# Query rows of a graph layer as three bf16 parts kept in DRAM, and a ring of twenty gathered steps

## The diff under test

The query rows go to a separate buffer. ScalarE rounds them to bf16, GpSimd subtracts, ScalarE rounds the rest, and GpSimd subtracts again, so that three bf16 parts sum to the fp32 value exactly. These steps follow each other one tile apart; ScalarE stores the parts in DRAM six tiles behind. During the table stage ScalarE's queue loads them back into the slots, which grow to 384 fp32 elements and are allocated only then. In the edge stage the transposed one-hot is bf16, and each product with query rows is three bf16 matmuls. To make room, the ring of gathered steps falls from 24 to 20, and the broadcast rows from three chunks to two halves of one chunk. Chunk buffers go from 3 to 5, the ring of weighted values from 3 to 4, and the clearing of semaphores, with its barrier, moves from before the table stage to after it.

```diff
-RING = 3
+RING = 5
+KVR = 20
+WR = 4
+QP = 3
+PITCH = QP * D // 2
+QL = 5
...
+class Lagged:
+    def __init__(self, g, j, lag):
+        m = 2 * g.off + j - lag
+        self.n, self.turn = 2 * GU * g.k + m, g.k + m // (2 * GU)
+        self.pos, self.half = m % (2 * GU), m % GU
+
+    def there(self):
+        return not isinstance(self.n, int) or 0 <= self.n < NT
...
                 dve.wait_ge(s_g[0], n + 1)
-                dve.tensor_tensor(c.slots[:, ds(n + 1, 1), 0:D].rearrange("p a d -> p (a d)"),
-                                  pqk[0:P, 0:D], bias[:, 0, :], ALU.add)
+                wait(dve, s_rest, n - GU + 1)
+                dve.tensor_tensor(qf[:, Lagged(g, j, 0).half, :], pqk[0:P, 0:D], bias[:, 0, :], ALU.add).then_inc(s_qf, 1)
...
+            def q_rest(g, j):
+                t = Lagged(g, j, 2)
+                if t.there():
+                    pool.wait_ge(s_hi, t.n + 1)
+                    wait(pool, s_lo, t.n - GU + 1)
+                    pool.tensor_tensor(qr[:, t.half, :], qf[:, t.half, :], qp[:, t.pos, 0, :], ALU.subtract).then_inc(s_rest, 1)
+
+            def q_low(g, j):
+                t = Lagged(g, j, 4)
+                if t.there():
+                    pool.wait_ge(s_mid, t.n + 1)
+                    pool.tensor_tensor(qp[:, t.pos, 2, :], qr[:, t.half, :], qp[:, t.pos, 1, :], ALU.subtract).then_inc(s_lo, 1)
...
+            def q_high(g, j):
+                t = Lagged(g, j, 1)
+                if t.there():
+                    act.wait_ge(s_qf, t.n + 1)
+                    wait(act, s_qo[t.pos], 16 * t.turn)
+                    act.activation(qp[:, t.pos, 0, :], qf[:, t.half, :], ACT.Copy).then_inc(s_hi, 1)
+
+            def q_middle(g, j):
+                t = Lagged(g, j, 3)
+                if t.there():
+                    act.wait_ge(s_rest, t.n + 1)
+                    act.activation(qp[:, t.pos, 1, :], qr[:, t.half, :], ACT.Copy).then_inc(s_mid, 1)
+
+            def store_q(g, j):
+                t = Lagged(g, j, 6)
+                if t.there():
+                    act.wait_ge(s_lo, t.n + 1)
+                    act.dma_start(q_d[ds(t.n * P, P), :], qp[:, t.pos, :, :].rearrange("p a d -> p (a d)")
+                                  ).then_inc(s_qo[t.pos], 16)
...
+        @block.scalar
+        def _(act):
+            act.wait_ge(s_in, 16 * (4 * (GC + 1) + 1))
+            q_rows = q_d.rearrange("(g t p) d -> g p t d", t=NT // QL, p=P)
+            for g in range(QL):
+                for lo, hi in ((0, 112), (112, P)):
+                    act.dma_start(c.slots[lo:hi, 1 + g * (NT // QL):1 + (g + 1) * (NT // QL), :].bitcast(BF16),
+                                  q_rows[g, lo:hi, :, :]).then_inc(st.q_in[min(g, 1)], 16)
...
-        kv = sb("kv", [EP, RING, SPC, 2, ROW])
+        kv = sb("kv", [EP, KVR, 2, ROW])
         idx = sb("idx", [EP, RING, T], I32)
-        rb = sb("rb", [128, RING, SPC, EG], BF16)
+        rb = sb("rb", [128, 2, SPC // 2, EG], BF16)
         oh = sb("oh", [EP, OR, 2, P])
-        ohT = sb("ohT", [P, OR, 2, EP])
+        ohT = sb("ohT", [P, OR, 2, EP], BF16)
...
             def gather(k):
                 for s in range(SPC):
-
-                    wait(pool, S["weighted"], (k.c - RING) * SPC + s + 1)
+                    r = k.place(s, KVR)
+
+                    wait(pool, S["weighted"], k.c * SPC + s - KVR + 1)
...
                 wait(pe, S["prod"], q - 1)
                 for j in range(2):
-                    m = pe.matmul(pq[s % 2][0:EP, j * D:(j + 1) * D], ohT[:, s % OR, j, :],
-                                  c.slots[:, ds(n + 1, 1), 0:D].rearrange("p a d -> p (a d)"), start=True, stop=True)
+                    for part in range(QP):
+                        m = pe.matmul(pq[s % 2][0:EP, j * D:(j + 1) * D], ohT[:, s % OR, j, :],
+                                      c.slots[:, ds(n + 1, 1), part * D // 2:(part + 1) * D // 2]
+                                      .rearrange("p a d -> p (a d)").bitcast(BF16), start=part == 0, stop=part == QP - 1)
                 m.then_inc(S["query_rows"], 1)
```

More of the change, by code:

```diff
@@ L122, in _ @@
                                base=0, pattern=[[-1, 128]], channel_multiplier=1)
[L124 to L128, removed]
 class Consts:
@@ L137, in __init__, with add_slots @@
         self.lane = sb("lane", [128, 1])
-        self.slots = sb("slots", [P, NT + 1, SLOT])
         self.mixmat = sb("mixmat", [128, KC, D])
+    def add_slots(self, ctx, nc):
+        self.slots = ctx.enter_context(nc.sbuf_tensor("slots", [P, NT + 1, PITCH], F32))
+class Lagged:
[5 more added lines that the diff above has]
+        return not isinstance(self.n, int) or 0 <= self.n < NT
 class Group:
@@ L171, in group_bodies, with node_phase @@
         body(Group(0, g))
-def node_phase(nc, c, used, x, w, kv_d, s1_d, qm_d):
+def node_phase(nc, c, used, x, w, kv_d, s1_d, qm_d, q_d):
     with ExitStack() as ctx:
@@ L199, in node_phase @@
         s1 = sb("s1", [P, 2, D])
+        qf = sb("qf", [P, GU, D])
+        qr = sb("qr", [P, GU, D])
+        qp = sb("qp", [P, 2 * GU, QP, D], BF16)
         eq = sb("eq", [P, 2, D])
@@ L235, in node_phase @@
         s_qk = sem("qk_taken")
+        s_qf, s_hi, s_rest, s_mid, s_lo = (sem(n) for n in ("q_made", "q_high", "q_rest", "q_middle", "q_low"))
+        s_qo = [sem(f"q_out{b}") for b in range(2 * GU)]
         s_vs = sem("vs_taken")
@@ L301, in _ @@
                     sp.wait_ge(s[b], 16 * (NT // 2))
+            for b in range(2 * GU):
+                sp.wait_ge(s_qo[b], 16 * ((NT + 2 * GU - 1 - b) // (2 * GU)))
         @block.vector
@@ L458, in body @@
                     with_bias(g.plus(1), 0)
+                for j in range(2):
+                    q_low(g, j)
+                    q_rest(g, j)
             reciprocal_root(Group(0, 0))
@@ L464, in _ @@
             mixq(NT - 1, 1, NGR - 1)
+            for n in range(NT, NT + 4):
+                q_low(Group(0, n // 2), n % 2)
+                q_rest(Group(0, n // 2), n % 2)
         @block.scalar
@@ L489, in body @@
                         keep_turned(n + 1, 1 - j)
+                    q_high(g, j)
+                    q_middle(g, j)
+                    store_q(g, j)
                     act.wait_ge(s_eqr, n + 1)
@@ L499, in _ @@
             group_bodies(act, body)
+            for n in range(NT, NT + 6):
+                q_high(Group(0, n // 2), n % 2)
+                q_middle(Group(0, n // 2), n % 2)
+                store_q(Group(0, n // 2), n % 2)
             def keyexp(k, b):
@@ L604, in within, with place, lap @@
         return not isinstance(self.c, int) or low <= self.c < high
-    def place(self, s):
-        return (self.off * SPC + s) % RING
+    def place(self, s, ring):
+        return (self.off * SPC + s) % ring
+    def lap(self, s, ring):
+        return RING * SPC // ring * self.i + (self.off * SPC + s) // ring
     def step(self, s):
@@ L621, in chunk_bodies, with chunk_turns @@
         body(Chunk(0, c))
-    turns = (NCH - 2 * RING) // RING
-    with eng.Fori(1, turns + 1) as i:
+    turns = NCH // RING - 1
+    with eng.Fori(1, turns) as i:
         for u in range(RING):
             body(Chunk(i, u))
-    for c in range(RING * (turns + 1), NCH + 2):
+    for c in range(RING * turns, NCH + 2):
+        body(Chunk(0, c))
+def chunk_turns(eng, body):
+    for c in range(RING):
+        body(Chunk(0, c))
+    with eng.Fori(1, NCH // RING - 1) as i:
+        for u in range(RING):
+            body(Chunk(i, u))
+    for c in range(NCH - RING, NCH):
         body(Chunk(0, c))
@@ L642, in __init__, with step_tables @@
         self.tile = sb("tile", [1, NSTEP], I32)
+        self.q_in = [ctx.enter_context(nc.semaphore(f"e_query_in{b}")) for b in range(2)]
         self.row_d = nc.dram_tensor("step_rows", (NSTEP, EG), BF16, kind="Internal").ap()
-def step_tables(nc, c, st, src, dst):
+def step_tables(nc, c, used, st, src, dst, q_d):
     with ExitStack() as ctx:
@@ L653, in sem @@
         def sem(name):
-            return ctx.enter_context(nc.semaphore("t_" + name))
+            used.append(nc.alloc_semaphore("t_" + name))
+            return used[-1]
         raw = sb("raw", [GP, 4, GC, EG], I32)
@@ L717, in _ @@
             cnt = Count(dve, s_v)
+            dve.memset(c.slots[:, 0, 0:SLOT], 0.0)
             dve.memset(ones[:, :], 1.0)
@@ L843, in edge_phase @@
         scale = sb("scale", [P, H])
-        wv = sb("wv", [EP, RING, 2, SLOT])
+        wv = sb("wv", [EP, WR, 2, SLOT])
         pq = [ps(f"pq{b}") for b in range(2)]
@@ L860, in edge_phase @@
         RBO = RB0
-        s_gath = [[sem(f"rows_in{r}_{s}") for s in range(SPC // 2)] for r in range(RING)]
+        s_gath = [sem(f"rows_in{r}") for r in range(KVR // 2)]
         names = ("idx_staged", "gather_go", "onehot", "onehotT", "query_rows", "prod", "scored",
@@ L867, in edge_phase @@
         S = {n: sem(n) for n in names}
-        s_rb = [sem(f"steprows_in{r}") for r in range(RING)]
+        s_rb = [sem(f"steprows_in{r}") for r in range(2)]
```

(42 more changed lines are left out.)

## What the kernel has to compute

```python
q = (x @ Wq + bq).reshape(n, H, D); k = ...; v = ...
alpha = jnp.sum(q[dst] * k[src], axis=-1) / jnp.sqrt(D)
m = jax.ops.segment_max(alpha, dst, num_segments=n)
ex = jnp.exp(alpha - m[dst])
denom = jax.ops.segment_sum(ex, dst, num_segments=n)
out = jax.ops.segment_sum((ex / (denom[dst] + 1e-16))[..., None] * v[src], dst, num_segments=n)
```

## The kernel as it stood

| what | value |
|---|---|
| time, median of 3 runs | 2703.62 us (2701.97 to 2707.28) |
| the profiled execution | 2709.7 us, span 2708.0 us |
| busy over the span: PE, DVE, ACT, POOL | 2154.4, 2079.9, 1316.1, 1423.1 us |
| node stage, 0 to 450 us with the tables: PE, DVE, ACT, POOL | 376.15, 255.19, 91.00, 112.22 us busy |
| edge stage, 540 to 1640 us: PE, DVE, ACT, POOL | 876.19, 1020.55, 770.61, 709.74 us busy |
| DMA in the same stretches | 0.30 and 0.68 of the engines' time, 99 and 196 GB/s |
| gather of key and value rows | 880 issues, 3.9 us from issue to landing (median) |
| first table instruction, first load of the edge stage | 361.49 us, 417.60 us |

### Its profile

One profiled execution on the slowest core, in us unless ns is written; L12 is line 12 of the kernel. 1 busy time (PEld: TensorE's weight loads), 2 busy tenths in 40 slices (PEclk: granted clock), 3 DMA queues, 4 the chain that ended last, 5 costly groups with the idle time before them and its releaser, 6 DMA issues. The chain is left out here.

```text
span 2708.0 us, 50917 instructions
## 1 busy us (share of the span) xinstructions
PE 2154.4 (80%) x8980; PEld 1468.0 (54%) x8981; DVE 2079.9 (77%) x6467; ACT 1316.1 (49%) x4776; POOL 1423.1 (53%) x1563
## 2 busy tenths in 40 slices
PE   7999856777877878777787778748999998388980
PEld 3444533555554555555554555537888887266760
DVE  5766436999999999999999999936878887344546
ACT  2222301767766776667766677733434343122320
POOL 2333006766666666666666666314767777244440
PEclk9999976999999999999999999978999999699995
DMA  3333106876667666666666667342222222233338
GB/s 124 119 116 118 37 27 201 234 208 193 192 195 205 201 186 195 197 199 194 190 196 198 194 190 206 104 125 83 73 62 68 67 76 59 64 94 95 102 86 290
DMA packets 196244, 390.09 MB, mean 144 GB/s; under 512 B 41501, under 2 KB 113453, under 8 KB 196065
## 3 DMA queue, kind: packets, MB, share of 16 engines
q0 software_dynamic: 97024, 259.51, 34.1%
q1 hardware_dynamic: 89962, 120.95, 13.8%
q10 hardware_dynamic: 9079, 7.96, 0.9%
HBM read 326.99 MB, written 61.11 MB: 143 GB/s over the span
## 5 line engine op out<-in xcount | busy, mean ns | idle before, releaser
L899 POOL DMA_INDIRECT e_kv<-kv_rows,e_idx x880 | 861.0, 978 | 503.9 <-ACT e_wv L1081 229.0
L1081 ACT ACTIVATE e_wv<-e_kv,e_ex 128x65 f32<-128x65 f32 x3520 | 872.0, 337 | 127.0 <-PE e_pa L1144 123.9
L1134 PE MATMUL e_pq<-slots,e_ohT 125*128 x1760 | 506.2, 412 | 70.1 <-DVE e_ohT L931 51.9
L1144 PE MATMUL e_pa<-e_wv,e_oh 128*125 128x260 f32 x1760 | 504.7, 410 | 13.7 <-ACT e_wv L1081 4.4
L1134 PEld LDWEIGHTS e_pq<-slots,e_ohT 125*128 125x128 f32 x1760 | 321.3, 198 | 222.4 <-issue 186.9
L943 DVE TENSOR_TENSOR e_prod<-e_pq,e_kv 128x512 f32<-128x512 f32 x440 | 297.9, 677 | 71.3 <-issue 52.3
L1144 PEld LDWEIGHTS e_pa<-e_wv,e_oh 128*125 128x125 f32 x1760 | 302.6, 192 | 77.9 <-ACT e_wv L1081 14.1
L949 DVE TENSOR_REDUCE e_score<-e_prod 128x8 f32<-128x512 f32 x440 | 297.4, 676 | 5.0 <-issue 3.2
L1843 POOL DMA_INDIRECT expert_rows<-m_y,m_dest x108 | 127.8, 1183 | 188.7 <-DVE m_y L1925 181.6
L964 DVE SCALAR_TENSOR_TENSOR slots<-slots,e_keep,e_pa 125x260 f32 x440 | 208.8, 475 | 13.9 <-PE e_pa L1144 7.5
L1697 PE MATMUL d_pffn<-d_W,d_fT 128*125 128x256 f32 x800 | 191.4, 389 | 0.0
(11 more groups left out here) (292 smaller groups left out, 3327.5 us busy)
## 6 DMA issues: line engine op xcount, KB each, us to landing
e_rb<-step_rows SPq DMA_DIRECT2D x55, 512.0 KB, 5.4
e_kv<-kv_rows,e_idx POOLq DMA_INDIRECT x880, 3.9
m_tk<-token_rows SPq DMA_DIRECT2D x108, 126.0 KB
kv_rows<-n_kv SPq DMA_DIRECT2D x50, 252.0 KB
f_ya<-expert_rows SPq DMA_DIRECT2D x25, 448.0 KB
n_xt<-in_x_dram SPq DMA_DIRECT2D x25, 250.0 KB
skip_rows<-n_s SPq DMA_DIRECT2D x50, 125.0 KB
mixq_rows<-n_qm SPq DMA_DIRECT2D x50, 125.0 KB
```

The source lines that it names most:

```text
L899: pool.indirect_dma_start(out=kv[:, k.ring, s, j, :], out_offset=None, in_=kv_d[:, :], in_offset=bass.IndirectOffsetOnAxis(ap=idx[:, k.rin ...
L1081: m = act.activation(w4[:, j, h, :], kv[:, k.ring, s, j, D + h * VH:D + (h + 1) * VH], ACT.Copy, scale=ex[:, k.ring, h, 2 * s + j:2 * s + ...
L1134: m = pe.matmul(pq[s % 2][0:EP, j * D:(j + 1) * D], ohT[:, s % OR, j, :], c.slots[:, ds(n + 1, 1), 0:D].rearrange("p a d -> p (a d)"), sta ...
L1144: m = pe.matmul(pa[s % 2][0:P, 0:SLOT], oh[:, s % OR, j, :], wv[:, k.place(s), j, :], start=j == 0, stop=j == 1)
```

## Measured

Slower: a run takes 0.87% more time than it did.

The changed kernel takes 2727.34 us (median of 4 runs, 2725.19 to 2730.07) against 2703.3 us before: a ratio of 1.0087, 95% interval 1.007 to 1.0104. It is slower, by 24 us, and the interval lies wholly above 1.

The account below looks back on a forecast made before the run. The prediction took VectorE to set the pace of the edge steps, at 3.05 us a step. About 75 us gained there at the middle, less 5 us given back, made 2632 us, with a range of 2596 to 2674 us.

Parts of the forecast that it names:

- 75 us gained in the edge stage: Edge steps: shorter one-hot, 50 to 80 us, plus less idle time ahead of products, 10 to 20 us; about 75 at the middle.
- about 5 given back: Costs of node-stage instructions (0 to 10 us), loads of the parts (0 to 5) and shorter ring (0 to 10), summed as 5 us.
- Both engines idle more than half of that stretch, so I charge 0 to 10 us: Node stage: two ScalarE copies and two GpSimd subtractions added a tile would cost 0 to 10 us.
- The one-hot: Edge steps, VectorE: transposed one-hot written as bf16 falls from 363 to 180 to 250 ns, 50 to 80 us over 440 steps.
- Six bf16 matmuls: Edge steps, TensorE: six bf16 instructions take 0.7 to 1 us in place of four fp32 ones at 1.03 us.
- The idle time of VectorE ahead of the products: Edge steps: 47.3 us in 328 steps before; the exchanged matmuls were to take 10 to 20 us off it.
- The ring of 20 steps: Edge steps: ring of gathered steps cut from 24 to 20 leaves 2 to 3 us to spare; charged 0 to 10 us.
- the slower kernel that the forecast named: Edge steps: gathers land later than 3.9 us, products wait 2.5 us in each of 55 chunks, 138 us, 2770 us; slower 0.09.
- The loads of the query parts: Table stage: loads of the parts run while tables are computed, charged 0 to 5 us.

## Afterwards

### Why the prediction was wrong

The forecast was 2632 us, from 75 us gained in the edge stage and about 5 given back; the middles of its own terms make 80 and 12.5, and 2636 us, a slip that decides nothing. 24 us were lost.

**The step that failed: "Both engines idle more than half of that stretch, so I charge 0 to 10 us" for the node stage.** It priced the instructions that ScalarE and GpSimd gain there and left out what their store costs. The node tiles took 61.5 us longer. The cause is the added DMA traffic of 187.5 KB a tile, stored as 125 rows, on DMA engines that the stage's other transfers had nearly filled. Four measurements show it. The kernel before, with nothing but a store of as many bytes and its own four buffers added, took 70.6 us more. The changed kernel with that store cut into 112 and 13 rows took 2683.4 us, 44 us less, with the stage's DMA share at 0.42 and 140 GB/s in place of 0.33 and 121. With the key and value rows cut in the same way it took 2661.68 us, and the node tiles ended at 285.6 us, as before the change. And with GpSimd freed of its longest wait by two more buffers it took 2725.93 us, as slow as the change: the waits between GpSimd, ScalarE and TensorE that the trace shows are how the lack of bandwidth arrives, not its source.

The traces of the kernels before and after show it too. Counted from the start and duration of every DMA packet in 40 to 270 us, five packets were in flight for 69% of the time and six for 25 and 26%, before and after the change; fewer than five for 0.8 and 0.6% of it, more than eight for under 0.1%.
The profile of the kernel before had the sign. A DMA share of 0.30 in the node stage reads like room for two thirds more; but the share stood at three tenths in every slice of that stage while GpSimd waited 104.2 us of 230 for a store (40 to 270 us, before). A mean over sixteen engines can be a few that are full. TensorE was busy in 229.77 of these 230 us too, so the stage stood at two limits at once, and idle time on ScalarE and GpSimd said nothing of either.

The Trainium skill, "DMA: Bandwidth & Descriptors", in "Why a DMA increments its semaphore by 16 and not by 1", says that a DMA is split over the largest number of engines, up to 16, that divides the slowest dimension on both sides, and names 100 partitions, which run on 10. By that rule 125 rows run on 5 engines, a share of 0.31 (an estimate from that page), 112 rows on 16 and 13 rows on 13. The traces agree: the share was 0.33 in all kernels here that left 125 rows whole, with 627 or 814.5 KB a tile, a little above 0.31, as a sixth packet was in flight for a quarter of the time. No cut other than 112 and 13 rows was tried, so the rule was not tested at other row counts.

**The one-hot: right direction, half the size.** The forecast was 180 to 250 ns from 363, 50 to 80 us; it became 298 ns, 65 ns less, 29 us over 440 steps. The row it was taken from, 880 elements in 608 ns, was read as a rate, as if a shorter operation shrank with its length. Two table operations with constants, on 440 and 880 elements, give an estimate of 156 ns that do not depend on the length, and one with a per-partition scalar 61 ns more. By that estimate the fp32 one-hot was already running at the 0.51 ns an element of that row, so only some 131 of its 343 ns (median) could shrink, and they about halved. With a constant in place of the per-partition scalar the median fell from 277 to 217 ns, those 60 ns. That further saving, 26 us over 440 steps, shortened the edge stage by 8.5 us only: time taken off this operation did not come back in full.

The Trainium skill, "VectorE: DVE Perf Modes", in "The perf-mode tier table", has a scalar operation on bf16 in SBUF at four times the base rate and on fp32 at twice. The step from 131 ns for the elements, read as bf16 and written as fp32, to 60 ns with bf16 on both sides agrees; the whole operation's time does not follow it.

**What held.** Six bf16 matmuls took 0.82 to 0.88 us in place of 1.03 for four of fp32, within the forecast 0.7 to 1. The idle time of VectorE ahead of the products fell from 71.3 to 45.7 us over the edge stage, 25.6 us and more than the forecast 10 to 20; that the shorter matmuls alone did it was not shown. The ring of 20 steps cost nothing that the trace shows: over the whole stage the products waited 9.6 us for gathers, 14.9 before. So the slower kernel that the forecast named, with products waiting 2.5 us a chunk for late gathers, did not come; the kernel was slower for another reason. The rows of the products over the edge stage, before and after (busy time, mean ns of one, idle time before them and what ended it):

```profile
L943 DVE TENSOR_TENSOR e_prod<-e_pq,e_kv 128x512 f32<-128x512 f32 x440 | 297.9, 677 | 71.3 <-issue 52.3 <-DMA e_kv<-kv_rows,e_idx 14.9
```

```profile
L1030 DVE TENSOR_TENSOR e_prod<-e_pq,e_kv 128x512 f32<-128x512 f32 x440 | 297.8, 677 | 45.7 <-issue 29.0 <-DMA e_kv<-kv_rows,e_idx 9.6 <-PE e_pq L1225 3.0
```

The loads of the query parts cost little: from the first table instruction to the first addition passed 115.3 us, 113.7 before, 1.6 of a forecast 0 to 5. Together the edge stage gained 48.3 us, against about 75. The one-hot's 29 and the idle time's 25.6 would make 55; idle time ahead of the score reduction rose in turn, from 5.0 to 11.1 us, and the rest was not taken apart.

**A small loss of its own.** Between the last tile and the tables 3.8 us more passed. The kernel after, from its timeline, shows ScalarE issuing the last four stores for 4.00 us before the first exponential of the keys, which had its input earlier:

```profile
355.52 4.00 ACTq L546 DMA_DIRECT2D query_parts<-n_qp  x4
359.57 0.72 ACT L574 ACTIVATE n_ek<-n_ek 125x256 f32<-125x256 f32 x2 [3.64 <-issue]
```

### What to carry to other kernels

A DMA share that stands still over a stage can be a limit at any height, as 0.33 was here: add bytes to such a stage only after asking on how many engines its transfers run. Storing 112 rows, a multiple of 16, and 13 apart in place of 125 gave back 44 us for one store and 22 us for a second. A chain of waits between engines that ends in a DMA is tested for the bytes as well as for the order: a buffer more at the wait, which here moved it to the next store with no clear gain (1.4 us), helps to tell them apart. To price a shorter or narrower VectorE operation, take the slope between two lengths and the fixed part separately, from rows with the same kind of scalar operand.

### What the runs showed of the hardware

Stores of the same bytes at 125 rows and at 112 and 13 rows differ. With 125 rows some five DMA packets were in flight at a time (five for 69% of it); with both stores cut more than eight were for 41% of the time. The node stage moved 121 GB/s at a DMA share of 0.33 with the first, 140 GB/s at 0.42 with the query parts cut, and 154 GB/s at 0.56 with the key and value rows cut too, where TensorE, no longer the transfers, was busy throughout. A scalar operation of VectorE with a per-partition scalar took about 60 ns more than one with a constant, at 440 fp32 elements (442 and 381 ns) and at 256 bf16 elements (277 and 217 ns).
